# Last stage of a conv and window-attention kernel: part of the hidden channels computed as plain fp32 in two column halves

### What is the reference?

```python
y = _layer_norm(x, ln2_g, ln2_b)
y = jax.lax.conv_general_dilated(y, w_ffn1, (1, 1), 'SAME', dimension_numbers=dn)   # 3 x 3, 48 -> 192
y = y * bn1_scale + bn1_shift
y = jax.nn.gelu(y, approximate=False)
y = jax.lax.conv_general_dilated(y, w_ffn2, (1, 1), 'SAME', dimension_numbers=dn)   # 1 x 1, 192 -> 48
y = y * bn2_scale + bn2_shift
return x + y
```

### Which lines change?

All in the last stage. The hidden channels are cut into 128 and 64 in place of 96 and 96. The 128 are computed from the split image as before, with eleven matmuls. The other 64 are computed from the unsplit image with four plain fp32 matmuls a chunk, for two chunks together: chunk t goes to partitions 0 to 63 of a bank, chunk t + 1 to partitions 64 to 127, their matmuls alternating. The second product has three matmuls: high and low weights side by side in the columns, and high and low parts of the 64 channels stacked in the rows; two additions on VectorE then gather the two halves of its output. The image is split strip by strip, two chunks ahead, and not image by image; the low part of a strip is taken on GpSimd, the shift is added on ScalarE chunk by chunk, and feeding back runs two chunks behind. `ya` and `yb` have two buffers, their split images one. The loops run over four images.

```diff
...
+        LOOP = 4
+        quad = LOOP * C1
         cw = sb("cw3", [128, PACK3.width])
-        wa_hi, wa_lo = sb("wa_hi", [128, 3 * HID], F32R), sb("wa_lo", [128, 3 * HID], F32R)
-        wb_hi, wb_lo = sb("wb_hi", [PP, HID], F32R), sb("wb_lo", [PP, HID], F32R)
-        wf_hi, wf_lo = sb("wf_hi", [half, 2 * C], F32R), sb("wf_lo", [half, 2 * C], F32R)
-        ya = sb("ya", [128, H * YW])
-        yb = sb("yb", [BO, H * YW])
-        ya_hi = [sb(f"ya_hi{a}", [128, H * YW], F32R) for a in range(2)]
-        ya_lo = [sb(f"ya_lo{a}", [128, H * YW], F32R) for a in range(2)]
-        yb_sp = [sb(f"yb_sp{a}", [PP, H * YW], F32R) for a in range(2)]
+        wa_hi, wa_lo = sb("wa_hi", [128, 3, HA], F32R), sb("wa_lo", [128, 3, HA], F32R)
+        wb_hi, wb_lo = sb("wb_hi", [PP, HA], F32R), sb("wb_lo", [PP, HA], F32R)
+        wf_a, wf_b = sb("wf_a", [HA, PP], F32R), sb("wf_b", [2 * HB, PP], F32R)
+        ya = [sb(f"ya{a}", [128, H * YW]) for a in range(2)]
+        yb = [sb(f"yb{a}", [BO, H * YW]) for a in range(2)]
+        ya_hi, ya_lo = sb("ya_hi", [128, H * YW], F32R), sb("ya_lo", [128, H * YW], F32R)
+        yb_sp = sb("yb_sp", [PP, H * YW], F32R)
         xr = [sb(f"xr{a}", [C, HW]) for a in range(2)]
-        hid = sb("hid", [half, slots, T1])
-        hid_hi, hid_lo = sb("hid_hi", [half, slots, T1], F32R), sb("hid_lo", [half, slots, T1], F32R)
-        ps_h = [ctx.enter_context(nc.psum_tensor(f"ps_h{i}", [128, 512], F32)) for i in range(slots)]
+        hid_a = sb("hid_a", [HA, 2, T1])
+        hid_a_hi, hid_a_lo = sb("hid_a_hi", [HA, 4, T1], F32R), sb("hid_a_lo", [HA, 4, T1], F32R)
+        hid_b = sb("hid_b", [2 * HB, 2, T1])
+        hid_b_sp = sb("hid_b_sp", [2 * HB, 4, T1], F32R)
+        ps_a = [ctx.enter_context(nc.psum_tensor(f"ps_a{i}", [128, 512], F32)) for i in range(4)]
+        ps_b = [ctx.enter_context(nc.psum_tensor(f"ps_b{i}", [128, 512], F32)) for i in range(2)]
         ps_f = [ctx.enter_context(nc.psum_tensor(f"ps_f{i}", [128, 512], F32)) for i in range(2)]
...
+        def strip(c):
+            return slice(c * R1 * YW, (c + 1) * R1 * YW)
+        def each_quad(engine, slots):
+            slots(0, False)
+            with engine.Fori(1, B // LOOP - 1) as m:
+                slots(m, False)
+            slots(B // LOOP - 1, True)
...
+            def ahead(m, k):
+                a = k % 2
+                pair, chunks = m * 2 + k // 2, m * quad + k * C1 + C1
+                sp.wait_ge(a_mm, chunks)
+                load_ya(pair + 1, a)
+                load_yb(pair + 1, a)
+                sp.wait_ge(result, chunks)
+                sp.dma_start(out[m * LOOP + k, :, :], xr[a][:, :]).then_inc(out_done[a], 16)
+                sp.wait_ge(out_done[a], pair * 16 + 16)
+                load_x(pair + 1, a)
+            with sp.Fori(0, B // LOOP - 1) as m:
+                for k in range(LOOP):
+                    ahead(m, k)
+            for k in range(LOOP - 2):
+                ahead(B // LOOP - 1, k)
...
-            def images(m):
-                for U in range(4 * C1):
-                    pool.wait_ge(hid_hi_set, m * (4 * C1) + U + 1)
-                    pool.tensor_tensor(hid_lo[:, U % slots, :], hid[:, U % slots, :], hid_hi[:, U % slots, :],
-                                       ALU.subtract).then_inc(hid_lo_set, 1)
-
-            with pool.Fori(0, B // 2) as m:
-                images(m)
+            def split_lo(t, T):
+                a, c = T // C1 % 2, T % C1
+                pool.wait_ge(ya_hi_set, t + 1)
+                if started(t, C1):
+                    pool.wait_ge(a_mm, t - C1 + 1)
+                pool.tensor_tensor(ya_lo[:, strip(c)], ya[a][:, strip(c)], ya_hi[:, strip(c)], ALU.subtract).then_inc(y_a_set, 1)
+            def hidden_lo(t, T):
+                pool.wait_ge(a_hi_set, t + 1)
+                if started(t, 4):
+                    pool.wait_ge(f_mm, t - 3)
+                pool.tensor_tensor(hid_a_lo[:, T % 4, :], hid_a[:, T % 2, :], hid_a_hi[:, T % 4, :], ALU.subtract).then_inc(a_lo_set, 1)
+            def slots(m, last):
+                for T in range(quad):
+                    t = m * quad + T
+                    if not last or T + 2 < quad:
+                        split_lo(t + 2, (T + 2) % quad)
+                    if started(t, 1):
+                        hidden_lo(t - 1, (T - 1) % quad)
+            for t in range(2):
+                split_lo(t, t)
+            each_quad(pool, slots)
+            hidden_lo(LAST, quad - 1)
 
         @block.tensor
         def _(pe):
-            def convolve(bank, a, c, k):
-                rows = slice(c * R1, (c + 1) * R1)
-                hidden = slice(k * half, (k + 1) * half)
-
-                def pixels(tile, kw):
-                    return tile.rearrange("q (r n) -> q r n", r=H)[:, rows, kw:kw + W]
-
+            def pixels(tile, c, kw):
+                return tile.rearrange("q (r n) -> q r n", r=H)[:, c * R1:(c + 1) * R1, kw:kw + W]
+            def convolve_b(m, t, T):
+                for i in range(2):
+                    a = (T + i) // C1 % 2
+                    if i == 0 or (T + i) % C1 == 0:
+                        loads = (m * LOOP + (T + i) // C1) // 2 + 1 if isinstance(m, int) else m * (LOOP // 2) + (T + i) // C1 // 2 + 1
+                        pe.wait_ge(ya_in[a], loads * (Y_DMAS * 16))
+                        pe.wait_ge(yb_in[a], loads * (Y_DMAS * 16))
+                pair = T // 2
+                if started(t, 4):
+                    pe.wait_ge(gelu_b_done, m * (quad // 2) + pair - 1)
+                by_column = w("wa").rearrange("q (k m) -> q k m", k=3)
+                for tap in range(4):
+                    for i in range(2):
+                        a, c = (T + i) // C1 % 2, (T + i) % C1
+                        bank = ps_b[pair % 2][HB * i:HB * i + HB, 0:T1]
+                        if tap < 3:
+                            mm = pe.matmul(bank, by_column[:, tap, HA:HID], pixels(ya[a][:, :], c, tap), start=tap == 0, stop=False)
+                        else:
+                            mm = pe.matmul(bank, w("wb")[0:C, HA:HID], pixels(yb[a][0:C, :], c, 0), start=False, stop=True)
+                mm.then_inc(b_mm, 1)
+            def convolve_a(t, T):
+                c = T % C1
+                pe.wait_ge(y_a_set, t + 1)
+                pe.wait_ge(y_b_set, t + 1)
+                if started(t, 4):
+                    pe.wait_ge(gelu_a_done, t - 3)
+                bank = ps_a[T % 4]
                 for kw in range(3):
                     for i, (weights, image) in enumerate(((wa_hi, ya_hi), (wa_hi, ya_lo), (wa_lo, ya_hi))):
...
+                        pe.matmul(bank[:, 0:T1], weights[:, kw, :], pixels(image[:, :], c, kw), start=kw == 0 and i == 0, stop=False)
+                pe.matmul(bank[:, 0:T1], wb_hi[:, :], pixels(yb_sp[:, :], c, 0), start=False, stop=False)
+                pe.matmul(bank[:, 0:T1], wb_lo[:, :], pixels(yb_sp[:, :], c, 0), start=False, stop=True).then_inc(a_mm, 1)
 
             def feed_back(t, T):
 
-                pe.wait_ge(hid_lo_set, 2 * t + 2)
-                if not isinstance(t, int) or t >= 2:
+                pe.wait_ge(b_lo_set, t + 1)
+                pe.wait_ge(a_lo_set, t + 1)
+                if started(t, 2):
                     pe.wait_ge(result, t - 1)
-                for k in range(2):
-                    slot, m = (2 * T + k) % slots, slice(k * C, (k + 1) * C)
-                    for i, (weights, hidden) in enumerate(((wf_hi, hid_hi), (wf_lo, hid_hi), (wf_hi, hid_lo))):
-                        mm = pe.matmul(ps_f[T % 2][0:C, 0:T1], weights[:, m], hidden[:, slot, :],
-                                       start=k == 0 and i == 0, stop=k == 1 and i == 2)
-                mm.then_inc(f_mm, 1)
-
...
+            def slots(m, last):
+                for T in range(quad):
+                    t = m * quad + T
+                    if T % 2 == 0:
+                        convolve_b(m, t, T)
+                    convolve_a(t, T)
+                    if started(t, 2):
+                        feed_back(t - 2, (T - 2) % quad)
+            pe.wait_ge(weights_in, 16)
+            pe.wait_ge(w_lo_set, 4)
+            each_quad(pe, slots)
+            feed_back(LAST - 1, quad - 2)
+            feed_back(LAST, quad - 1)
...
+            def hidden_a(t, T):
+                act.wait_ge(a_mm, t + 1)
+                if started(t, 2):
+                    act.wait_ge(a_lo_set, t - 1)
+                act.activation(hid_a[:, T % 2, :], ps_a[T % 4][:, 0:T1], ACT.Gelu, bias=w("t1a"), scale=w("s1a")).then_inc(gelu_a_done, 1)
+                act.wait_ge(gelu_a_done, t + 1)
+                if started(t, 4):
+                    act.wait_ge(f_mm, t - 3)
+                act.activation(hid_a_hi[:, T % 4, :], hid_a[:, T % 2, :], ACT.Copy).then_inc(a_hi_set, 1)
+            def gelu_b(m, t, T):
+                pair = T // 2
+                act.wait_ge(b_mm, m * (quad // 2) + pair + 1)
+                if started(t, 4):
```

(245 more changed lines are left out.)

### What did one profiled run look like?

How to read it: one execution, slowest core, us unless ns; L and a number is a source line. 1 busy time by engine, 2 the same in 40 slices (tenths; PEclk the granted TensorE clock), 3 DMA queues, 4 the chain that set the end, 5 groups by cost and what they waited for, 6 DMA issues and landing times. The chain is left out here.

```text
span 3990.3 us, 95518 instructions
## 1 busy us (share of the span) xinstructions
PE 3711.8 (93%) x33140; PEld 2678.4 (67%) x33140; DVE 2432.0 (61%) x3923; ACT 2334.6 (59%) x4212; POOL 2240.8 (56%) x2186
## 2 busy tenths in 40 slices
PE   6889789999999999999999999959999999999999
PEld 3556566666666666666666666647777777777776
DVE  4544367777777777777777777743444434444343
ACT  3343167777777777777777777734444444444444
POOL 1111156666666666666666666635655656556564
PEclk7898899999999999999999999979999999999999
DMA  4331111111111111111111111145445454454542
GB/s 105 97 97 48 56 32 37 37 37 37 37 37 39 38 38 38 37 37 37 37 37 37 39 38 38 35 72 99 76 86 88 70 98 75 86 88 70 98 75 47
DMA packets 235743, 229.73 MB, mean 58 GB/s; under 512 B 118064, under 2 KB 230704, under 8 KB 232624
## 3 DMA queue, kind: packets, MB, share of 16 engines
q1 hardware_dynamic: 235696, 229.14, 28.2%
HBM read 151.26 MB, written 77.76 MB: 57 GB/s over the span
## 5 line engine op out<-in xcount | busy, mean ns | idle before, releaser
L1233 POOL TENSOR_TENSOR hid_lo<-hid,hid_hi 96x448 fp32r<-96x448 f32 x448 | 771.2, 1727 | 583.5 <-ACT hid_hi L1306 583.5
L613 POOL TENSOR_TENSOR kex<-ks,cw 112x294 f32<-112x294 f32 x1024 | 734.3, 752 | 232.1 <-ACT ks L865 232.1
L1303 ACT ACTIVATE hid<-ps_h,cw 96x448 f32<-96x448 f32 x448 | 324.0, 723 | 728.0 <-PE ps_h L1254 728.0
L1365 DVE SCALAR_TENSOR_TENSOR xr<-ps_f,cw,xr 48x448 f32<-48x448 f32 x224 | 151.3, 676 | 773.2 <-PE ps_f L1265 773.2
L673 PE MATMUL ps_s<-kex,qbd 112*98 112x294 f32 x2048 | 591.9, 410 | 0.0
L1250 PE MATMUL ps_h<-ya_hi,wa_hi 128*96 128x448 f32 x1344 | 501.4, 373 | 30.1 <-DVE yb_sp L1339 30.1
L1250 PE MATMUL ps_h<-ya_hi,wa_lo 128*96 128x448 f32 x1344 | 498.4, 371 | 0.0
L1250 PE MATMUL ps_h<-ya_lo,wa_hi 128*96 128x448 f32 x1344 | 498.2, 371 | 0.0
L1012 DVE TENSOR_TENSOR s<-ps_s,bias 98x294 f32<-98x294 f32 x1024 | 434.9, 454 | 14.1 <-PE ps_s L673 2.1
L673 PEld LDWEIGHTS ps_s<-kex,qbd 112*98 112x98 f32 x2048 | 318.0, 165 | 165.8 <-issue 80.2
L888 ACT ACTIVATE pt<-ps_t 98x588 f32<-98x588 f32 x512 | 338.6, 661 | 120.1 <-PE ps_t L684 114.5
(11 more groups left out here) (152 smaller groups left out, 6767.4 us busy)
## 6 DMA issues: line engine op xcount, KB each, us to landing
ya<-y_chunks SPq DMA_DIRECT2D x64, 532.9 KB, 6.4
y_chunks<-y SPq DMA_DIRECT2D x256, 76.1 KB, 1.8
xin<-x_chunks SPq DMA_DIRECT2D x256, 73.5 KB, 2.5
xres<-x_chunks SPq DMA_DIRECT2D x256, 73.5 KB, 1.9
x_chunks<-xo SPq DMA_DIRECT2D x256, 73.5 KB, 1.8
out<-xr SPq DMA_DIRECT2D x32, 588.0 KB, 8.2
yb<-y_chunks SPq DMA_DIRECT2D x96, 177.6 KB, 8.2
xr<-x_chunks SPq DMA_DIRECT2D x32, 514.5 KB, 5.6
```

Of the source, the lines that this page charges most:

```text
L613: pool.tensor_tensor(kex[a][:, win, :, :], ks[:, win, :].unsqueeze(1).to_broadcast([PP, HEADS, N]), w("head").unsqueeze(2).to_broadcast([P ...
L1233: pool.tensor_tensor(hid_lo[:, U % slots, :], hid[:, U % slots, :], hid_hi[:, U % slots, :], ALU.subtract).then_inc(hid_lo_set, 1)
L1303: act.activation(hid[:, U % slots, :], ps_h[U % slots][0:half, 0:T1], ACT.Gelu, bias=w("t1")[:, U % 2:U % 2 + 1], scale=w("s1")[:, U % 2:U ...
```

### What were the times without the change?

| what | value |
|---|---|
| median of 3 runs | 3990.65 us (3989.6 to 3991.79) |
| the profiled execution's own time | 3992.1 us |
| its span in the profile | 3990.3 us |
| granted TensorE clock, mean over the span | 0.972 |
| TensorE busy, whole span | 3711.8 us (93%) |
| VectorE, ScalarE, GpSimd busy | 2432.0, 2334.6, 2240.8 us |
| from 3000 to 3500 us (last stage): TensorE | 492.76 of 500 us, 2360 matmuls, granted clock 1.00 |
| same stretch: VectorE, ScalarE, GpSimd | 210.61, 219.15, 293.25 us |

### What was expected?

TensorE was taken to bound the last stage, about 1,340 of 3,990 us; a chunk going from 5.83 to 4.73 us saves 1.10 us x 224 = 246 us, giving 3,745 us, range 3,712 to 3,825.

### Did it help?

New time over old: 0.9287, so faster.

The changed kernel takes 3706.65 us (median of 4 runs, 3703.68 to 3707.44) where the kernel before takes 3990.64 us (4 runs, 3989.6 to 3991.79): the ratio is 0.9287, 95% interval 0.9271 to 0.9303. It is 284 us faster.

What follows compares the result with a forecast made beforehand.

Steps and rivals of the forecast that it cites:

- The two halves overlap: Last stage, plain fp32 passes: sixteen half-width passes run as eight pairs, 3.3 to 3.5 us, or 1.65 to 1.75 us a chunk.
- this case: Last stage: the halves do not overlap, a chunk takes 6.2 us, the kernel about 4,075 us; chance of slower 0.06.
- The second product: Last stage, TensorE: its 6 matmuls a chunk become 3, at 0.208 us each.
- 5.83 us for 28 split matmuls ... Other engines only wait for it: Last stage before the change: TensorE issues a chunk's 28 matmuls back to back, 0.208 us each, and sets the pace.
- I put 0.1 us a chunk on top: Last stage: reserve in case GpSimd's two subtractions, 3.45 us a chunk, stretch further beside VectorE and come near TensorE's pace.
- the 4.63 us that were taken for TensorE alone: Changed last stage: TensorE's chunk, 2.91 us of split matmuls plus 1.65 to 1.75 us of fp32 passes, put at 4.55 to 4.65 us.
- under 4.1 us: Changed last stage, VectorE a chunk: two adds at 0.68 us and four strip operations, each less than that.

### Why the direction was right and the gain too small

The main cause of the gain: TensorE is the limit of the last stage before and after, and a chunk of 448 pixels costs it 4.66 us in place of 5.93 us, because 11 of its 22 split convolution matmuls give way to plain fp32 passes that run two at a time, one in each half of the columns (1.65 us a chunk), 3 of the 6 matmuls of the second product go, and a wait of 0.10 us a chunk goes too: 14 x 0.208 + 0.10 - 1.65 - 0.09 (lost where the two kinds of matmul meet) = 1.27 us. 1.27 us x 224 chunks is 284 us; measured were 284 us (3990.64 to 3706.65 us).

- **The two halves overlap: right, and decisive.** The forecast took this from the first stage of the kernel before, where eight half-width passes had taken 3.26 us although one lasted almost 1 us, and put the sixteen passes of a pair of chunks at 3.3 to 3.5 us. They take 3.31 us. With the same matmuls issued half by half, and nothing else changed, they take 6.58 us and the kernel 4076.4 us, slower than the kernel before. The forecast had priced this case at about 4,075 us; that it came so close is partly luck, since it reckoned 6.2 against 5.83 us a chunk and the runs showed 6.29 (2,797 records in 800 us, 44 to two chunks) against 5.93. The section "Why this matters for your kernels" in the Trainium skill's page "TensorE: Matmul & The Clock Gate" says that matmuls whose outputs lie in distinct column groups run concurrently. The trace agrees for fp32 halves of 64 columns (twelve passes in 2.48 us, six in 2.47 us). Its section "The mechanism" adds that matmuls start and end strictly in program order; the half-by-half run agrees: the first pass of the second half began at 3212.09 us, when the last pass of the first half ended (3211.19 + 0.96 = 3212.15 us).
- **The second product: right.** Three matmuls in place of six were put at 0.208 us each saved. With five in place of three, and one addition less on VectorE, the kernel takes 3800.7 us, 94 us more; 2 x 0.208 x 224 is 93 us.
- **"5.83 us for 28 split matmuls ... Other engines only wait for it": the first step that failed.** 5.83 us was read between two matmuls inside one image. The mean over the stage was 5.93 us (3,777 matmul records in 800 us, 28 to a chunk), because once an image TensorE waited for GpSimd's subtraction ahead of the second product, starts 0.97 us apart in place of 0.21 us. That subtraction took 4.93 us in place of 1.15 us, since VectorE was splitting the next image. The count of matmuls over 500 us was in the table of the profile and would have given 5.93 us. With the second product of the kernel before moved from one chunk behind to two (more hidden buffers and an earlier split came with it), that wait is gone, the pace is 5.82 us and the kernel takes 3960.7 us, 28 us less. The changed kernel feeds back two chunks behind as well and TensorE has no such wait, so it gains this too. This mis-sized term is worth 0.10 x 224 = 22 us of the 38 us missed.
- **"I put 0.1 us a chunk on top" for GpSimd: the second.** The chunk was forecast at 4.73 us and takes 4.66 us, 0.07 x 224 = 16 us. GpSimd did not come near TensorE's pace: its two subtractions take 1.27 and 1.33 us where 1.73 us each was reckoned, and TensorE was busy for all of the 800 us looked at. That it stretches beside VectorE was true (1.15 us alone; up to 4.93 us beside it before, up to 1.54 us after), though the mean of 1.73 us that was read does not show it. So the reserve of 0.10 us was not needed. Only 0.07 us of it shows in the result, because the 4.63 us that were taken for TensorE alone (of 4.55 to 4.65 us; the terms add up to 4.56 to 4.66 us) were 0.03 us too little. The measured terms are 14 x 0.208 = 2.91 us, 3.31 / 2 = 1.655 us, and, without a term of its own in the forecast, (0.08 + 0.10) / 2 = 0.09 us for the borders between plain fp32 halves and split matmuls, where starts lie 0.29 and 0.31 us apart and not 0.21 us: 4.66 us. In the Trainium skill, the page "TensorEngine Tiling (Array Packing)", section "Key Properties", says that changing the tiling mode drains TensorE. The trace shows a loss of 0.08 to 0.10 us at each border, but no run here takes a border away, so that a drain is its cause is not shown.
- **VectorE "under 4.1 us": wrong, at no cost here.** It takes 4.47 us a chunk. The forecast let each of four strip operations last at most 0.68 us, and the subtraction of 48 x 464 elements takes 1.52 us on average, about 1.0 us of it waiting for GpSimd's (next section but one). It stays under 4.66 us, and the run with five matmuls and an addition less on VectorE, slower by just the price of the matmuls, shows that it did not set the pace. By these two numbers it would be the next limit: as an estimate, 4.66 - 4.47 = 0.2 us a chunk (0.3 us by its busy share of 94%) is all that TensorE could still gain ahead of it while that waiting lasts.

The range was too narrow on its fast side because both mis-sized terms had the same sign: a pace of the old kernel that was taken too fast, and a reserve on the new one that was not used. With either one alone the time would have lain inside it (3,723 or 3,729 us).

### What carries over to other kernels?

Read the pace of a stage from the number of matmul records over a long stretch and not from two starts in the middle of a run: waits that come once an image are in the one and not in the other. Two matmuls with 64 output columns were as cheap as one where they wrote different halves of the partitions and were issued in turn; issued one half after the other they cost the double, and a 7% gain became a 2% loss. A reserve for an engine that has slack belongs into the range, not into the forecast.

### What did the runs show of the hardware that was not expected?

VectorE's and GpSimd's subtractions, both with two operands in SBUF, did not run at the same time in these places; one waited until the other was through. The timeline of the changed kernel shows the two engines next to each other:

```profile
3204.48 1.30 POOL L1256 TENSOR_TENSOR ya_lo<-ya,ya_hi 128x464 fp32r<-128x464 f32 x1 [1.59 <-DVE ya_hi L1426]
3204.73 1.54 DVE L1429 TENSOR_TENSOR yb_sp<-yb,yb_sp 48x464 fp32r<-48x464 f32 x1
...
3209.46 1.26 POOL L1256 TENSOR_TENSOR ya_lo<-ya,ya_hi 128x464 fp32r<-128x464 f32 x1 [0.99 <-PE ps_f L1326]
3209.72 1.50 DVE L1429 TENSOR_TENSOR yb_sp<-yb,yb_sp 48x464 fp32r<-48x464 f32 x1
```

In both cases VectorE starts 0.25 us after GpSimd and ends 0.49 to 0.50 us after it (3206.27 against 3205.78, 3211.22 against 3210.72). In all 224 pairs of the stage VectorE starts second and ends 0.49 to 0.50 us after GpSimd. The same operation of the kernel before took 3535 ns for 3248 elements, so 464 of them are about 0.50 us of work (3535 x 464 / 3248): that is just the time that was left after GpSimd had ended.

Before, GpSimd was the one that was held up:

```profile
3209.94 3.25 POOL L1233 TENSOR_TENSOR hid_lo<-hid,hid_hi 96x448 fp32r<-96x448 f32 x1 [1.07 <-ACT hid_hi L1306]
3210.34 1.83 DVE L1330 CAST ya_hi<-ya 128x3248 fp32r<-128x3248 f32 x1
```

Its subtraction of 1.15 us took 3.25 us beside VectorE's rounding of a whole image (a cast with one operand) and 4.93 us beside VectorE's subtraction of one, and ended 1.0 us after VectorE each time. With short strips most of the waiting moved to VectorE. The Trainium skill, page "SBUF — State Buffer", section "SBUF: two separate sides", describes the port pair of the two engines as an exclusive lock for the whole instruction, which whoever starts first gets. The trace agrees that one of the two waits for the other to end. It does not agree on which one, if the start is the one that the trace records: GpSimd is recorded as the first in both kernels, by 0.25 us after and by 0.40 us before (3209.94 against 3210.34), and only before was it the one that waited. What decides it is not shown. No run here moved one of the two subtractions to another engine either, so what that would give was not tried.
